# Strip copies by pairs, sums and sines in new places, and a split of slot 0's last pairs, in a state space convolution followed by an adapter

## The diff under test

SyncE copies group 1's rows in four parts, a pair each, and issues them behind all of group 0's strips; each pair's strips wait for their own part. Before, group 1's one copy stood in front of group 0's last pair. On TensorE the k rows of groups 2 and 3 stand one place later and those of group 4, with group 3's bound sum, behind all of group 1. On ScalarE the sines of group 4 stand ahead of group 2's cast, and two Sin instructions of one column are added. On VectorE the ids go from ahead of the loop to behind it. At the end both of group 7's last two pairs are split for slot 0 from slices of their own (`split_late`), and the first 56 channels' low part stands ahead of mask (7,2); TensorE runs nine small matmuls ahead of slot 0's waits.

The diff, without comments and renamed declarations:

```diff
...
     F_B0, F_B1, F_FIRST, F_ADAPTER, F_TWO, F_ACTIVE, F_NUMBER, F_ODD = range(FIELDS)
-    WARM_START, WARM_SECOND = 26, 16
+    WARM_START, WARM_SECOND, WARM_MIDDLE = 26, 16, 9
     PEEL = 4
...
-            def copy_first_rows(k):
-                sp.wait_ge(k_stored, 16)
-                sp.dma_start(k_dram[2 * k:2 * k + 2].rearrange("h q n -> q h n"),
-                             k_row[2 * k:2 * k + 2].unsqueeze(0).to_broadcast([COPIES, 2, KROW])
-                             ).then_inc(first_copied[k], 16)
+            def copy_rows_of_pair(g, k):
+                sp.wait_ge(k_stored, 16 * (g + 1))
+                h = g * GH + 2 * k
+                sp.dma_start(k_dram[h:h + 2].rearrange("h q n -> q h n"),
+                             k_row[h:h + 2].unsqueeze(0).to_broadcast([COPIES, 2, KROW])
+                             ).then_inc(pair_copied[k], 16)
...
-                if g == 0:
-                    sp.wait_ge(first_copied[k], 16)
-                else:
+                if g < 2:
+                    sp.wait_ge(pair_copied[k], 16 * (g + 1))
+                if g > 0:
...
             for k in range(NPAIR):
-                copy_first_rows(k)
-            for g in range(NG - 1):
-                if g > 0:
-                    sp.wait_ge(k_copied, 16 * g)
+                copy_rows_of_pair(0, k)
+            for k in range(NPAIR):
+                load_strips(0, k)
+            for k in range(NPAIR):
+                copy_rows_of_pair(1, k)
+            for g in range(1, NG - 1):
+                if g > 1:
+                    sp.wait_ge(k_copied, 16 * (g - 1))
                 for k in range(NPAIR):
                     load_strips(g, k)
-                    if k == (2 if g == 0 else 1):
+                    if k == 1:
                         copy_rows(g + 1)
-            sp.wait_ge(k_copied, 16 * (NG - 1))
+            sp.wait_ge(k_copied, 16 * (NG - 2))
             for k in range(NPAIR):
...
             add_masked(NG - 2)
-            add_masked(NG - 1, [0, 1, 2])
-            add_identity(0)
+            add_masked(NG - 1, [0, 1])
+            add_identity(0, [0])
+            pool.wait_ge(late_lo_ready, 1)
+            add_masked(NG - 1, [2])
+            add_identity(0, [1, 2, 3])
...
             scaled_magnitudes(2)
+            act.wait_ge(coef_ready, 2)
+            nc.scalar.activation(sin2[:, 0:1], angle2[:, 0:1], ACT.Sin)
             k_high(0)
...
             rest_of_magnitudes()
+            nc.scalar.activation(sin2[:, 0:1], angle2[:, 0:1], ACT.Sin)
             exchange(3)
...
             store_k(3)
+            sines(4)
             x_high(2)
-            sines(4)
             exchange(4)
...
             act.wait_ge(added, (NG - 1) * NPAIR)
-            act.wait_ge(conv_done, (NG - 1) * NPAIR + 2)
+            act.wait_ge(conv_done, (NG - 1) * NPAIR + 1)
             high_parts(first_slot, 0, slice(0, H - GH), early_hi_ready)
+            act.wait_ge(added, NG * NPAIR - 2)
+            high_parts(first_slot, 0, slice(H - GH, H - 4), z_hi_ready)
+            split_high(0)
             act.wait_ge(added, NG * NPAIR - 1)
-            high_parts(first_slot, 0, slice(H - GH, H - 2), z_hi_ready)
-            split_high(0)
             act.wait_ge(added_last, 1)
...
             angles(4)
+            mask_pair(1, 0)
             k_low(3)
-            mask_pair(1, 0)
             x_scales(2)
...
-            link(v.tensor_scalar(wrap, ids_i, 0.0, float(NA), ALU.is_lt, ALU.mult))
-            link(v.tensor_tensor(ids, ids_i, wrap, ALU.add))
-            link(v.tensor_scalar(ids, ids, 0.0, NA - 1.0, ALU.max, ALU.min))
-            v.tensor_reduce(least_adapter, ids[0:1, 0:B], AX, ALU.min).then_inc(least_ready, 1)
...
+            link(v.tensor_scalar(wrap, ids_i, 0.0, float(NA), ALU.is_lt, ALU.mult))
+            link(v.tensor_tensor(ids, ids_i, wrap, ALU.add))
+            link(v.tensor_scalar(ids, ids, 0.0, NA - 1.0, ALU.max, ALU.min))
+            v.tensor_reduce(least_adapter, ids[0:1, 0:B], AX, ALU.min).then_inc(least_ready, 1)
...
             dve.wait_ge(early_hi_ready, 2)
+            low_parts(first_slot, 0, slice(0, H - GH), early_lo_ready)
+            def split_late(k):
+                heads = slice(H - GH + 2 * k, H - GH + 2 * k + 2)
+                def late(part):
+                    return part[:, 0, :, :].rearrange("p c (j h) -> p j c h", j=2)[:, :, :, heads]
+                dve.wait_ge(masked, 2 * ((NG - 1) * NPAIR + k + 1))
+                dve.wait_ge(x_loaded, NG)
+                if k == NPAIR - 1:
+                    dve.wait_ge(late_lo_ready, 1)
+                for j in range(2):
+                    chain.mark(v.tensor_tensor(late_slices[:, j, :, :].unsqueeze(3),
+                                               z_hcb[:, :, heads, bass.ds(first_slot[j], 1)],
+                                               mid[:, k % 2, :, :].rearrange("p e (c b) -> p c e b", c=NB)[:, :, :, bass.ds(first_slot[j], 1)],
+                                               ALU.add))
+                dve.wait_ge(dve_step, chain.n)
+                v.tensor_copy(late(z_hi), late_slices[:, :, :, :]).then_inc(late_hi_ready, 1)
+                dve.wait_ge(late_hi_ready, k - 1)
+                v.tensor_tensor(late(z_lo), late_slices[:, :, :, :], late(z_hi).bitcast(f32),
+                                ALU.subtract).then_inc(late_lo_ready, 1)
             mask_pair(NG - 1, 2)
-            low_parts(first_slot, 0, slice(0, H - GH), early_lo_ready)
+            split_late(2)
             dve.wait_ge(z_hi_ready, 2)
-            low_parts(first_slot, 0, slice(H - GH, H - 2), z_lo_ready)
+            low_parts(first_slot, 0, slice(H - GH, H - 4), z_lo_ready)
             mask_pair(NG - 1, NPAIR - 1)
-            dve.wait_ge(masked, 2 * NG * NPAIR)
-            dve.wait_ge(x_loaded, NG)
-            last_mid = mid[:, (NPAIR - 1) % 2, :, :]
-            for j in range(2):
-                chain.mark(v.tensor_tensor(last_pair_first_slot[:, j, :, :].unsqueeze(3),
-                                           z_hcb[:, :, H - 2:H, bass.ds(first_slot[j], 1)],
-                                           last_mid.rearrange("p e (c b) -> p c e b", c=NB)[:, :, :, bass.ds(first_slot[j], 1)],
-                                           ALU.add))
-            dve.wait_ge(dve_step, chain.n)
-            def last_pair_of(part):
-                return part[:, 0, :, :].rearrange("p c (j h) -> p j c h", j=2)[:, :, :, H - 2:H]
-            v.tensor_copy(last_pair_of(z_hi), last_pair_first_slot[:, :, :, :]).then_inc(last_hi_ready, 1)
-            dve.wait_ge(last_hi_ready, 1)
-            v.tensor_tensor(last_pair_of(z_lo), last_pair_first_slot[:, :, :, :], last_pair_of(z_hi).bitcast(f32),
-                            ALU.subtract).then_inc(last_lo_ready, 1)
+            split_late(NPAIR - 1)
             last_pair = z_pair[:, H // 2 - 1, :, :].rearrange("p e n -> p (e n)")
-            v.tensor_tensor(last_pair, last_pair, last_mid.rearrange("p e n -> p (e n)"),
+            v.tensor_tensor(last_pair, last_pair, mid[:, (NPAIR - 1) % 2, :, :].rearrange("p e n -> p (e n)"),
                             ALU.add).then_inc(added_last, 1)
...
             sum_x_bound(1)
-            k_rows_made(2)
-            convolve(0, 1)
+            convolve(0, 1, lambda: k_rows_made(2))
             convolve(0, 2)
             convolve(0, 3)
-            convolve(1, 0, lambda: k_rows_made(3))
+            convolve(1, 0)
+            convolve(1, 1, lambda: k_rows_made(3))
             sum_x_bound(2)
-            convolve(1, 1)
             convolve(1, 2)
+            convolve(1, 3)
+            k_rows_made(4)
             sum_x_bound(3)
-            convolve(1, 3, lambda: k_rows_made(4))
             with pe.Fori(2, NG - 3) as g:
...
                 with_low(1)
+                with_low(2)
                 with_high(3)
-                with_low(2)
                 with_low(3, stop=True)
...
             pe.wait_ge(table_ready, 1)
+            for _ in range(WARM_MIDDLE):
+                mm(banks[5][:, 0:P], ident[:, :], ident[:, :], start=True, stop=True)
             pe.wait_ge(masked, 2 * NG * NPAIR)
...
             pe.wait_ge(z_lo_ready, 2)
-            pe.wait_ge(last_lo_ready, 1)
+            pe.wait_ge(late_lo_ready, 2)
             first_slot()
...
```

6 lines of the change are left out of this document (3 added, 3 removed).

## What the kernel has to compute

```python
dtA = (-exp(log_A_real) + 1j * A_imag) * exp(log_dt)[:, None]
K = 2.0 * einsum('hn,hnl->hl', Cs, exp(dtA[:, :, None] * arange(L))).real   # Cs: C (exp(dtA) - 1) / A
u_m = x * (arange(L) < length[:, None])[:, None, :]
y = irfft(rfft(u_m, 2 * L) * rfft(K, 2 * L))[..., :L] + u_m * D[:, None]
x = x + y * mask
x = x + einsum('bsi,boi->bso', x, weight[adapter_ids])
```

## Where the time went without the edit

| | us |
|---|---|
| median of 3 runs (354.74, 356.31, 356.72) | 356.31 |
| the profiled execution | 354.95 |
| its span, first to last instruction | 353.2 |
| busy: TensorE | 310.4 (88%) |
| busy: VectorE | 215.2 (61%) |
| busy: ScalarE | 151.7 (43%) |
| busy: POOL | 118.7 (34%) |
| on the chain that ended last: L1235, the slots after slot 0 | 49% |
| on the same chain: L1135, the convolution | 15% |

### Its profile

The page is one execution under the profiler, slowest core; times in us unless marked ns, Lnnn a source line. Parts: engine busy times, 40 slices in busy tenths (PEclk is TensorE's granted clock), DMA queues, the critical chain, the costliest instruction groups (busy, mean ns, idle before and its releaser), DMA issues.

```text
span 353.2 us, 8212 instructions
## 1 busy us (share of the span) xinstructions
PE 310.4 (88%) x2604; PEld 272.7 (77%) x2605; DVE 215.2 (61%) x352; ACT 151.7 (43%) x210; POOL 118.7 (34%) x133
## 2 busy tenths in 40 slices
PE   0049789499999999977999999999999999999993
PEld 0049679498989999976888888888888888888882
DVE  5979987559889667669637740963312873196200
ACT  1956474824346501037508532653331753473200
POOL 4022665346596662565005301810001600250000
...
DMA packets 20602, 81.60 MB, mean 231 GB/s; under 512 B 4512, under 2 KB 4704, under 8 KB 16992
## 3 DMA queue, kind: packets, MB, share of 16 engines
...
## 4 chain that ended last, share of the span: by engine, by line
PE 70%; DVE 15%; DMA 5%; issue 4%; ACT 3%; DVEq 1%; SPq 0%; ACTq 0%
PE bank L1235 49%; PE bank L1135 15%; PE bank L1201 4%; DMA strips<-k_padded 3%; ACT magnitude L592 2%; DMA k_row<-k_tile 2%; DVE turns L766 2%; DVE mid L842 1%; DVE phase L767 1%; DVE phase L760 1%; PE bank L1116 1%; DVE factor L778 1%; DVE z_lo L1027 1%; DVE scratch L729 1%; DMA small<-in_params 1%
## 5 line engine op out<-in xcount | busy, mean ns | idle before, releaser
L1135 PE MATMUL bank<-x,strips 128*128 (+8 forms) x1536 | 102.4, 228 | 2.1 <-DMA strips<-k_padded 2.1
L1135 PEld LDWEIGHTS bank<-x,strips 128*128 128x128 f16 x1536 | 98.4, 99 | 5.6 <-DMA strips<-k_padded 1.8
L509 POOL TENSOR_TENSOR w_raw<-w_raw,ident 128x128 f32<-128x128 f32 x40 | 40.4, 1033 | 118.5 <-DMA w_raw<-in_w 105.6
L1235 PE MATMUL bank<-w_hi,z_lo 128*128 128x512 f32 x256 | 78.8, 389 | 0.0
L1235 PE MATMUL bank<-w_hi,z_hi 128*128 128x512 f32 x256 | 78.8, 389 | 0.0
L1235 PE MATMUL bank<-w_lo,z_hi 128*128 128x512 f32 x256 | 78.7, 389 | 0.0
L487 POOL TENSOR_TENSOR z<-z,mid 128x512 f32 (+1 forms) x31 | 46.3, 1505 | 41.6 <-DVE mid L842 41.5
L1027 DVE TENSOR_TENSOR z_lo<-z,z_hi 128x512 fp32r<-128x512 f32 (+2 forms) x36 | 37.2, 1073 | 34.6 <-ACT z_hi L661 34.5
L1235 PEld LDWEIGHTS bank<-w_hi,z_hi 128*128 128x128 f32 x256 | 48.0, 188 | 10.0
L1235 PEld LDWEIGHTS bank<-w_hi,z_lo 128*128 128x128 f32 x256 | 48.0, 188 | 10.0
L1235 PEld LDWEIGHTS bank<-w_lo,z_hi 128*128 128x128 f32 x256 | 48.0, 188 | 9.9
...
## 6 DMA issues: line engine op xcount, KB each, us to landing
strips<-k_padded SPq DMA_DIRECT2D x64, 512.0 KB, 6.9
...
k_row<-k_tile ACTq DMA_DIRECT2D x8, 32.0 KB, 6.7
...
```

The costliest lines, as they stand in the source:

```text
L509: nc.gpsimd.tensor_tensor(diagonal, diagonal, ident[:, :], ALU.add).then_inc(diag_ready, 1)
L1135: last = mm(conv_ps[k][:, e * COL + d * B:(e + 1) * COL], strips16[:, k, e, k_part, d, :], x16[:, bass.ds(g % 2, 1), x_part, col:col + (NB ...
L1235: last = mm(slot_ps[par][half][:, :], left_[:, par, c, :], right[:, c, half * HALF:(half + 1) * HALF], start=(c == 0 and left_ is z_hi and ...
```

## Expected

TensorE alone was taken to bound the kernel from 160.69 us to the end. Gains of 5.3 - 0.1 + 1.2 = 6.4 us take 354.95 to 348.55; 0.7 added gives 349.3 us, range 346.5 to 354.0.

## Timing with the edit

New time over old: 0.987, so faster.

The changed kernel takes 350.62 us (median of 20 runs), the kernel before 355.01 us (20 runs beside it): a ratio of 0.987, 95% interval 0.9838 to 0.9901, or 4.6 us faster (3.5 to 5.7). The forecast was 349.3 us, range 346.5 to 354.0. The profiled execution of the changed kernel took 352.27 us with a span of 350.6, so it is a high one, 1.65 over its median; the profiled one of before had 354.95 and 353.2.

The account below looks back on a forecast made before the run.

Parts of the forecast that it names:

- The start, +5.3: Groups 0 and 1: VectorE masks pair (1,3) at 72.1 instead of 77.45 us, gaining 5.3 us, bounds 2.8 and 6.6.
- what is late next is POOL's left factor: End of group 1: POOL's left factor of group 4, ending at 68.6 us, comes 0.9 us behind TensorE.
- rival (a): Late strips: four small copies move less per us, group 1's strips come 2.5 us later; 352.3 us, chance 0.17.
- The dummy activation, -0.1: ScalarE's table load and one-column activation before group 0's k rows cost 0.1 us, bounds 0 and 0.3.
- Passes whole through the loop: From group 2 on: any time gained before mask (1,3) carries whole through the repeating loop of 14.16 us.
- the loop still 14.16 us: Sign of being right: from group 2 on, the start of the last pair's sums still repeats every 14.16 us.
- rival (b): Gain eaten: strips 2.5 us late, TensorE idles 4 us before (1,0), one 1.2 GHz stay costs 3.4; 355.2 us, chance 0.12.
- a granted clock under 1.00 in group 1: Sign of being wrong: TensorE's granted clock falls below 1.00 during group 1's convolution.
- rival (c): Slower: clock falls in group 1, two stays of 6.8 us at 1.2 GHz, each costing 3.4; 359.3 us, chance 0.07.
- The end, +1.2: Last convolution to slot 1: earlier slices and warm matmuls start slot 1 sooner, gaining 1.2 us.
- at nothing: POOL holds (7,2)'s add, and behind it the diagonals of quarters 1 to 3: Before slot 0: POOL holds these until 156.8 us at no cost; quarter 1's split has 0.9 us of cover.
- the 0.7 added for that: Added to the forecast time: half of the 1.36 us by which the profiled run lay under the median.

Follow-up runs that it names:

- front_only: The changed kernel with the end of the kernel before: no split of the last two pairs, no warm matmuls ahead of slot 0; ratio to before 0.9804.
- pool_early_wait: The changed kernel with POOL's diagonals of all quarters ahead of its (7,2) add, and VectorE waiting for them between its first two weight splits; ratio to before 0.9853.
- one_copy: The changed kernel with group 1's rows copied in one transfer instead of four, at the same place; ratio to before 0.9884.
- tensor_only: The kernel before with TensorE's new order, group 3's low half of k and the ids moved; sines and copies as before; ratio 0.9988.
- pool_early: The changed kernel, but POOL adds the diagonals of all four quarters before waiting for the first late slices and adding (7,2); ratio to before 0.9843.
- split_waits: The changed kernel, but VectorE waits for POOL's diagonals of quarters 0 to 2 before its first slot 0 split, quarter 3's before its second; ratio to before 0.9821.
- no_warm: The changed kernel without the nine warm matmuls ahead of slot 0; ratio to before 0.9834.

## Looking back

### Why the prediction was right, and where it was wrong

**The start, +5.3: right in size, 4.97 in the profile.** By the mean masks of the traces with the new and the old start, 71.8 and 77.1, it is 5.3. (0,3) ran without a wait, to 53.3 (52.0 forecast); (1,0) began at 53.82 (53.5 forecast); POOL's left factor ended at 68.31 (68.6). The strip of (1,0) was on time by luck: it was issued at 49.60, not 47.9, and took 4.1 us, not 6.1. But "what is late next is POOL's left factor" failed: the strips of (1,2) landed at 63.7, not 61.4, since (1,1)'s last strip landed at 58.3, not 57.3, and group 2's copy (10.3 us from its issue) 4.1 us after it, not 2.8. So TensorE reached group 4's k rows at 70.03, 1.7 us after POOL. That is rival (a)'s delay, in group 1's second half instead of its first. It cost little because the scale steps behind it took 1.0 us, not 1.7. The prediction gave no shares of its parts. The runs give the moved sines 3.8 us of 4.6, the copies 1.5 and TensorE's order 0.4, each alone. TensorE's waits at 43 and 52 us were mostly slack: what set mask (1,3) was ScalarE's sequence cast, load, sine, exchange, sums. So the load and the sine behind the cast, two rows of ScalarE's timeline, were the finding of that profile.

**The dummy activation, -0.1: right** (0.14). No drain showed: in the kernel before the load stood 0.02 us behind the cast, and in the changed kernel the load at the start ran from 23.79 to 25.08, followed at once.

**Passes whole through the loop: right, but for a stay at 1.2 GHz in some traces.** In nine of the fourteen traces, the one of before among them, mask (1,3) to the end of the convolution takes 79.42 to 79.55 us whatever the mask's time. In four it is 80.8 to 80.9: those of the changed kernel, front_only, pool_early_wait and one_copy. In all four the granted clock is half for 3.4 us between 82.5 and 88.6. These four are also the ones where TensorE waited 2.27 to 2.46 us ahead of (1,2), and where it idled 1.62 to 1.63 us for ScalarE's sums just ahead of the stay (81.88 in the changed kernel). In the six others with TensorE's new order these waits are 1.0 to 1.65 and at most 1.50 us, and no stay began in that stretch (tensor_only's, from 74.8 to 78.2, began ahead of its mask and ran 2.0 us into it). (The fourteenth, pool_early's, has 79.82 and no stay.) So "the loop still 14.16 us" failed once (15.63 from 81.88 to the next, then 14.15), at a price of 1.4 us: rival (b)'s stay, at a smaller price. Which wait brings it, if one does, wasn't tried. Two of the four, front_only and pool_early_wait, have a second such stay, which begins with (1,2) right behind its wait: there 96 matmuls took 7.85 and 7.87 us in place of 6.26, and their masks (73.50, 73.07) are the latest of the seven. That is the sign of wrong "a granted clock under 1.00 in group 1", in the changed kernel's own start code. It cost 1.6 us for a stay of 3.4, not rival (c)'s 3.4 for one of 6.8. From front_only's timeline of TensorE:

```profile
63.27 7.85 PE L1142 MATMUL bank<-x,strips 128*128 128x256 f16 x96 [2.27 <-DMA strips<-k_padded]
```

**The end, +1.2 (bounds 0 to 2.5): this step failed.** It measured -0.83 in the two profiles. The old end spreads from 16.0 to 17.7 us over six traces (mean 16.7); the changed end shows 17.24 to 17.26 in three. The first half was right: first matmul 2.94 us behind the convolution (about 3 forecast), clock 1.00 in slot 0. The failed sentence is "at nothing: POOL holds (7,2)'s add, and behind it the diagonals of quarters 1 to 3". It counted how much later POOL starts, and not what it runs into. POOL's add met VectorE's small slices (1.29 us in place of 0.21 for the second), and its additions met VectorE's splits, which the change had moved 0.86 us nearer to the last convolution: 2.5 us each for 0.45. The earlier trace rows has the clue, two additions of 3.60 us in POOL's row at 162.44, read there as waiting for the weights. The Trainium skill, "SBUF — State Buffer", section "SBUF: two separate sides", states that VectorE and GpSimd share a pair of ports as an exclusive lock: when a VectorE instruction has two inputs in SBUF (the on-chip memory that the engines share) and a GpSimd instruction reads SBUF, the one that comes second blocks until the first is done. The trace agrees: an addition begun under a split, which reads w_raw and w_hi, ends 0.32 us after it (159.44 against 159.12), and beside a mask, which reads TensorE's bank, two additions take their usual 0.87 us. The bound from VectorE failed with it. In the kernel before, TensorE's last matmul of slot 0 ended at 173.48 and slot 1's low slices at 172.38, so a faster TensorE could gain 1.1 us and no more while the slices stood. The prediction let the splits, and the slices behind them, come 0.75 us earlier; measured from the last convolution matmul they ended 1.7 us later (17.20, before 15.48), since VectorE's last split waited 2.29 us for the late high part of quarter 3.

**The sum.** 6.4 us were forecast, 4.6 measured (3.5 to 5.7). The end's error of 2.0 us covers the difference; in the profiled execution the stay at 82.5 us takes another 1.4. The median of before fell from 356.31 in three runs to 355.01 in twenty, near the profiled 354.95, so of the 0.7 added for that almost nothing was due. That was luck: without it the forecast would have been 348.55, 2.1 below what was measured, and not 1.3.

No version beats the changed kernel beyond its interval; the lowest ratios are those of front_only (0.9804), split_waits (0.9821) and no_warm (0.9834), and all three intervals overlap the changed kernel's. That the end part is worth leaving out is likely by the traces (0.6 us of the means), and not settled by timing.
